# A graph network's dense layers paced by a step counter of their own instead of by the edge phases

### What does this kernel compute?

```python
edge_index = jnp.stack([src, dst])
x = _layernorm(x + _L0_gnn_ref(x, src, dst, ...))                       # attention, 4 heads, gated skip, PReLU
x = _layernorm(x + _L1_gnn_ref(x, edge_index, edge_weight, ...))        # max pooling of relu(x[src] * w @ P)
x = _layernorm(x + _L2_gnn_ref(x, edge_index, edge_type_9, 50000, ...)) # sum of messages, GRU cell
x = _layernorm(x + _L3_gnn_ref(x, edge_index, ...))                     # two GAT rounds with self loops
```

### Which lines change?

`d` no longer starts again with each phase. It counts up once from 0 to 257, at a rate that each phase is given by the value at its end (`D_END`). A layer's items start at 0, 49, 100, 151 and 200 on that counter. The last stages of a layer therefore fall into the first steps of the next phase, where calls for them are added, ahead of that phase's own calls. Phase a0 has two steps fewer. All operations, tiles and waits are as before.

```diff
-        TE = {"a0": EG + 6, "b0": EG + 8, "e1": EG + 7, "e2": EG + 5, "a3": EG + 5, ...}
-        D4_TICKS = 58
-        plan = []
+        TE = {"a0": EG + 4, "b0": EG + 8, "e1": EG + 7, "e2": EG + 5, "a3": EG + 5, ...}
+        D_END = {"a0": 49, "b0": 98, "e1": 148, "e2": 197, "a3": 228, "b3": 228, "a4": 258, "b4": 258}
+        plan, d0 = [], 0
         for ph in ("a0", "soft0", "b0", "e1", "e2", "a3", "soft3", "b3", "a4", "soft4", "b4"):
-            n = TE.get(ph, 1)
-            for tau in range(n):
-                d = (tau + n * (ph == "a4")) * D4_TICKS // (2 * n) if ph in ("a3", "a4") else tau
-                plan.append((ph, tau, d))
+            if ph[0] == "s":
+                plan.append((ph, 0, d0))
+                continue
+            for tau in range(TE[ph]):
+                plan.append((ph, tau, d0 + (tau + 1) * (D_END[ph] - d0) // TE[ph] - 1))
+            d0 = D_END[ph]
...
 # SyncE
                 elif ph == "b0":
+                    d_st(0, d - 6)
+                    d_ld(0, d)
                     b0_ld(tau)
                     b0_st(tau - 8)
-                    d_ld(1, d)
-                    d_st(1, d - 6)
+                    d_ld(1, d - 49)
+                    d_st(1, d - 55)
                     b0_ld2(tau - 3)
                 elif ph == "e1":
-                    d_ld(2, d)
+                    d_ld(1, d - 49)
+                    d_st(1, d - 55)
+                    d_ld(2, d - 100)
                     e1_ld(tau)
                     e1_st(tau - 7)
-                    d_st(2, d - 5)
+                    d_st(2, d - 105)
...
 # GpSimd
                 elif ph == "e1":
+                    d_rsp(1, d - 53)
                     e1_g(tau)
-                    d_np(2, d - 2)
-                    d_rsp(2, d - 3)
+                    d_np(2, d - 102)
+                    d_rsp(2, d - 103)
                     e1_rs(tau - 3)
...
 # TensorE
                 elif ph == "e2":
+                    d_T(2, d - 100)
+                    d_P0(2, d - 101)
+                    d_P1(2, d - 101)
+                    d_P2(2, d - 101)
+                    d_P3(2, d - 101)
                     e2_accp(tau - 2)
                     e2_gp1(tau - 3)
-                    d_Pa(3, d - 2)
+                    d_Pa(3, d - 153)
                     e2_Tx(tau - 1)
-                    d_Pb(3, d - 2)
+                    d_Pb(3, d - 153)
                     e2_T(tau)
                     e2_msgp(tau - 1)
-                    d_T(3, d)
+                    d_T(3, d - 151)
                     e2_gp0(tau - 2)
...
```

More of the change, by code:

```diff
@@ L347, in gnn_kernel @@
                         "pre": opened("soft_pre", 1), "exp": opened("soft_exp", 1), "done": opened("soft_done", 1)}
-        TE = {"a0": EG + 6, "b0": EG + 8, "e1": EG + 7, "e2": EG + 5, "a3": EG + 5, "b3": EG + 3, "a4": EG + 5, "b4": EG + 5}
-        D4_TICKS = 58
-        plan = []
+        TE = {"a0": EG + 4, "b0": EG + 8, "e1": EG + 7, "e2": EG + 5, "a3": EG + 5, "b3": EG + 3, "a4": EG + 5, "b4": EG + 5}
+        D_END = {"a0": 49, "b0": 98, "e1": 148, "e2": 197, "a3": 228, "b3": 228, "a4": 258, "b4": 258}
+        plan, d0 = [], 0
         for ph in ("a0", "soft0", "b0", "e1", "e2", "a3", "soft3", "b3", "a4", "soft4", "b4"):
-            n = TE.get(ph, 1)
-            for tau in range(n):
-                d = (tau + n * (ph == "a4")) * D4_TICKS // (2 * n) if ph in ("a3", "a4") else tau
-                plan.append((ph, tau, d))
+            if ph[0] == "s":
[4 more added lines that the diff above has]
+            d0 = D_END[ph]
         def phase_start(ph):
@@ L571, in _ @@
                 elif ph == "b0":
+                    d_st(0, d - 6)
+                    d_ld(0, d)
                     b0_ld(tau)
                     b0_st(tau - 8)
-                    d_ld(1, d)
-                    d_st(1, d - 6)
+                    d_ld(1, d - 49)
+                    d_st(1, d - 55)
                     b0_ld2(tau - 3)
                 elif ph == "e1":
-                    d_ld(2, d)
+                    d_ld(1, d - 49)
+                    d_st(1, d - 55)
+                    d_ld(2, d - 100)
                     e1_ld(tau)
                     e1_st(tau - 7)
-                    d_st(2, d - 5)
+                    d_st(2, d - 105)
                 elif ph == "e2":
-                    d_ld(3, d)
-                    d_st(3, d - 3)
+                    d_ld(2, d - 100)
+                    d_st(2, d - 105)
+                    d_ld(3, d - 151)
+                    d_st(3, d - 154)
                     e2_ld(tau)
@@ L587, in _ @@
                 elif ph == "a3":
-                    d_st(4, d - 9)
-                    d_res(4, d - 5)
+                    d_ld(3, d - 151)
+                    d_st(3, d - 154)
+                    d_st(4, d - 209)
+                    d_res(4, d - 205)
                     a3_ld(tau)
-                    d_ld(4, d)
+                    d_ld(4, d - 200)
                     a3_st(tau - 5)
@@ L759, in _ @@
                 elif ph == "b0":
-                    d_rsp(1, d - 4)
+                    d_rsp(1, d - 53)
                     b0_remaps(tau - 2)
                 elif ph == "e1":
+                    d_rsp(1, d - 53)
                     e1_g(tau)
-                    d_np(2, d - 2)
-                    d_rsp(2, d - 3)
+                    d_np(2, d - 102)
+                    d_rsp(2, d - 103)
                     e1_rs(tau - 3)
                 elif ph == "e2":
-                    d_rsp(3, d - 3)
+                    d_np(2, d - 102)
+                    d_rsp(2, d - 103)
+                    d_rsp(3, d - 154)
                     e2_g(tau)
@@ L771, in _ @@
                 elif ph == "a3":
+                    d_rsp(3, d - 154)
                     a3_g(tau - 2)
-                    d_resb(4, d - 5)
+                    d_resb(4, d - 205)
                 elif ph == "b3":
@@ L1195, in _ @@
                 elif ph == "b0":
+                    d_Pa(0, d - 2)
+                    d_Pb(0, d - 2)
+                    d_T(0, d - 1)
+                    d_dot(0, d - 2)
                     b0_agg(tau - 3)
-                    d_T(1, d - 2)
-                    d_Pa(1, d - 3)
+                    d_T(1, d - 51)
+                    d_Pa(1, d - 52)
                     b0_s(tau - 2)
-                    d_Pb(1, d - 3)
+                    d_Pb(1, d - 52)
                 elif ph == "e1":
-                    d_T(2, d)
-                    d_P0(2, d - 1)
+                    d_T(1, d - 51)
+                    d_Pa(1, d - 52)
+                    d_Pb(1, d - 52)
+                    d_T(2, d - 100)
+                    d_P0(2, d - 101)
                     e1_Tx(tau - 2)
-                    d_P1(2, d - 1)
+                    d_P1(2, d - 101)
                     e1_T(tau - 1)
-                    d_P2(2, d - 1)
+                    d_P2(2, d - 101)
                     e1_prod(tau - 1)
-                    d_P3(2, d - 1)
+                    d_P3(2, d - 101)
                     e1_F(tau - 2)
                 elif ph == "e2":
+                    d_T(2, d - 100)
+                    d_P0(2, d - 101)
+                    d_P1(2, d - 101)
+                    d_P2(2, d - 101)
+                    d_P3(2, d - 101)
                     e2_accp(tau - 2)
                     e2_gp1(tau - 3)
-                    d_Pa(3, d - 2)
+                    d_Pa(3, d - 153)
                     e2_Tx(tau - 1)
-                    d_Pb(3, d - 2)
+                    d_Pb(3, d - 153)
                     e2_T(tau)
                     e2_msgp(tau - 1)
-                    d_T(3, d)
+                    d_T(3, d - 151)
                     e2_gp0(tau - 2)
                 elif ph == "a3":
+                    d_Pa(3, d - 153)
+                    d_Pb(3, d - 153)
+                    d_T(3, d - 151)
                     a3_dots(tau - 4)
                     a3_T(tau - 3)
-                    d_Pa(4, d - 3)
-                    d_Pb(4, d - 3)
+                    d_Pa(4, d - 203)
+                    d_Pb(4, d - 203)
                     a3_Tx(tau - 2)
-                    d_T(4, d - 2)
+                    d_T(4, d - 202)
                 elif ph == "b3":
@@ L1536, in _ @@
                 elif ph == "b0":
+                    d_rs2(0, d - 5)
+                    d_w(0, d - 3)
+                    d_C(0, d - 1)
+                    d_ez(0, d - 2)
+                    d_out(0, d - 5)
+                    d_rs(0, d - 2)
                     b0_rs2(tau - 7)
@@ L1540, in _ @@
                     b0_ez(tau - 3)
-                    d_C(1, d - 2)
+                    d_C(1, d - 51)
                     b0_rs(tau - 4)
                     b0_w(tau - 5)
-                    d_out(1, d - 6)
+                    d_out(1, d - 55)
                     b0_out(tau - 7)
                 elif ph == "e1":
-                    d_out(2, d - 4)
-                    d_C(2, d)
+                    d_C(1, d - 51)
+                    d_out(1, d - 55)
```

(94 more changed lines are left out.)

### What did one profiled run look like?

How to read it: one execution, slowest core, us unless ns; L and a number is a source line. 1 busy time by engine, 2 the same in 40 slices (tenths; PEclk the granted TensorE clock), 3 DMA queues, 4 the chain that set the end, 5 groups by cost and what they waited for, 6 DMA issues and landing times.

```text
span 4718.9 us, 70414 instructions
## 1 busy us (share of the span) xinstructions
PE 3680.8 (78%) x20659; PEld 3064.5 (65%) x20954; DVE 3483.8 (74%) x12544; ACT 2277.9 (48%) x5788; POOL 2768.6 (59%) x2655
## 2 busy tenths in 40 slices
PE   4788885667667489898799999977758867767775
PEld 4788884667667466665577777757756657765554
DVE  5788888888888688988455555536666666649997
ACT  1555554365565578787344444434532235532222
POOL 4555551766666477777333333347734447748887
PEclk8777776887888799999788888977769987758887
DMA  2555553545555355554333333447746657755553
GB/s 86 175 167 166 167 166 113 161 155 161 156 158 164 117 177 190 193 190 155 119 123 126 126 126 126 126 147 255 272 155 199 203 196 270 264 173 163 162 166 118
DMA packets 357045, 781.99 MB, mean 166 GB/s; under 512 B 65026, under 2 KB 70479, under 8 KB 356540
## 3 DMA queue, kind: packets, MB, share of 16 engines
q1 hardware_dynamic: 300217, 688.55, 43.4%
q0 software_dynamic: 56448, 88.92, 6.8%
HBM read 493.54 MB, written 288.00 MB: 166 GB/s over the span
## 4 chain that ended last, share of the span: by engine, by line
PE 50%; DVE 29%; issue 9%; DMA 5%; ACT 5%; SPq 1%; POOL 1%; DVEq 0%; POOLq 0%; ACTq 0%
PE psum L811 22%; PE psum L1035 6%; PE psum L895 4%; PE psum L830 3%; DMA x<-b_f 3%; PE psum L808 3%; DVE dst L1699 2%; PE psum L868 2%; DVE du L1797 2%; PE psum L966 2%; PE psum L1024 2%; PE psum L1023 2%; DVE du L1785 2%; DVE est6b L1699 1%; DVE dw L1791 1%
## 5 line engine op out<-in xcount | busy, mean ns | idle before, releaser
L1262 ACT ACTIVATE du<-du,dsm 128x128 f32<-128x128 f32 x1568 | 623.4, 483 | 8.6 <-DVE dsm L1837 7.5
L635 POOL TENSOR_TENSOR dsm<-dsm,neg_half 128x8 f32<-128x8 f32 x147 | 244.2, 1661 | 464.9 <-DVE dsm L1708 464.9
L808 PE MATMUL psum<-split,ones_bf 128*128 128x512 bf16 (+2 forms) x1077 | 409.7, 380 | 123.5 <-DVE du L1775 60.9
L626 POOL DMA_INDIRECT e_xs<-x,src x392 | 405.7, 1035 | 144.2 <-issue 116.9
L626 POOL DMA_INDIRECT a_xs<-x,src x392 | 388.7, 992 | 130.8 <-issue 103.2
L811 PE MATMUL psum<-w,dT 128*128 128x128 f32 (+1 forms) x1568 | 428.6, 387 | 2.5
L727 POOL TENSOR_SCALAR b_diag<-ident,alpha 128x128 f32<-128x128 f32 x392 | 247.2, 648 | 277.2 <-PE psum L811 189.7
L808 PEld LDWEIGHTS psum<-split,ones_bf 128*128 128x128 bf16 x1372 | 159.8, 116 | 356.2 <-issue 181.7
L811 PE MATMUL psum<-m,dT 128*128 128x128 f32 x1568 | 284.8, 342 | 126.8 <-DVE du L1797 124.0
L1699 DVE BATCH_NORM_STATS2 dst<-psum 128x6 f32<-128x128 f32 x1176 | 255.8, 282 | 159.6 <-PE psum L811 141.1
L1035 PE MATMUL psum<-b_S,b_xs 128*128 128x256 f32 (+3 forms) x784 | 293.0, 526 | 98.2 <-issue 76.5
(11 more groups left out here) (318 smaller groups left out, 10521.8 us busy)
## 6 DMA issues: line engine op xcount, KB each, us to landing
x<-du SPq DMA_DIRECT2D x196, 512.0 KB, 2.9
dx<-x SPq DMA_DIRECT2D x196, 512.0 KB, 4.8
xdt_store<-a_xdT SPq DMA_DIRECT2D x147, 256.0 KB, 4.7
b_drow<-in_drow SPq DMA_DIRECT2D x147, 256.0 KB
b_xdT<-xdt_store SPq DMA_DIRECT2D x147, 256.0 KB
dx<-in_x SPq DMA_DIRECT2D x49, 512.0 KB, 4.1
x<-b_f SPq DMA_DIRECT2D x98, 256.0 KB, 3.9
e_xd<-x SPq DMA_DIRECT2D x98, 256.0 KB
```

What stands on the lines that cost most here:

```text
L626: gp.indirect_dma_start(out=to, out_offset=None, in_=frm, in_offset=bass.IndirectOffsetOnAxis(ap=index[:, c:c + 1], axis=0)).then_inc(s_se ...
L635: gp.tensor_tensor(sm[:, 5, :], sm[:, 4, :], neg_half[:, :], ALU.pow).then_inc(s["rs"].sem, 1)
L808: te.matmul(bank[:, 0:c1 - c0], ones_bf[:, :], split[:, which, c0:c1], start=True, stop=True)
L1262: last = sc.activation(to[:, g, :], frm[:, g, :], ACT.Identity, scale=sm[:, rs, g:g + 1], bias=sm[:, sh, g:g + 1])
```

### What were the times without the change?

| | |
|---|---|
| median of 3 runs | 4719.03 us (4715.45 to 4722.82) |
| profiled execution: its time, its span | 4720.69 us, 4718.9 us |
| busy share of the span: TensorE, its weight loads, VectorE, ScalarE, GpSimd | 78%, 65%, 74%, 48%, 59% |
| mean granted clock of TensorE | 0.829 of full speed |
| TensorE busy in 40 us in a3, from 3240, 3320 and 3440 us | 30.53, 30.54, 30.53 us |

### Faster or slower?

The kernel now needs 1.9% more time.

The changed kernel is slower: 4808.51 us (4794.75 to 4824.19, 4 runs) against 4720.85 us, a ratio of 1.0189 (1.0154 to 1.0223). The profiled execution is the longest of the four, so the two traces stand 103.5 us apart and the medians 88 us. Its page begins with

The account below looks back on a forecast made before the run. Steps were taken as bound by engines with both streams to run, which drain and refill together between phases. Idle time of 35 + 28 + 14 = 77 us, three quarters taken: 4719 - 58 = 4661 us, range 4605 to 4710.

Parts of the forecast that it names:

- idle engine time as room for work: Drain and refill steps between phases: freed dense items run there and can win the idle time, 77 us.
- 35 + 28 + 14 = 77 us: Idle time lost: VectorE about 35 us b0 to e1; TensorE about 28 e1 to e2, about 14 e2 to a3.
- full steps lighter by a tenth: Full steps: 49 dense items spread over 57, 56 or 54 steps make each lighter by about a tenth.
- The rival: Drain and refill: dense items stretch some 20 steps by 5 us each, 100 against 77, about 4742 us; slower 0.13.
- its warning: End of b0: a drain step is short now, with two dense normalisations on the chain 9.0 us apart.
- Into b0 little came back: Change into b0: nothing comes back, as the softmax still sits between the phases and stops every engine.
- the powers of GpSimd's queue and the loads of SyncE's: Between phases: they still stand behind the barrier in order; with the barrier, reason to take three quarters of 77, 58 us.
- Layer 4 changes too little to count: Layer 4 over a3 and a4: its change was taken as too small to count; no size given.

Follow-up runs that it names:

- e1: Not a follow-up run: an edge phase of the kernel; its eight sums behind the first took 101.7 us before the change and 121.4 us after.
- e2: Not a follow-up run: the edge phase after e1; first to last result took 801.7 us before the change and 788.2 us after.

### Why was the prediction wrong?

**Outcome and main cause.** A gain of 58 us to 4661 us was forecast, and the kernel took 4808.5 us, 88 us more than before. The main cause is that dense items put into the first and last steps of a phase stand in front of the edge phase's own calls in engine queues that run in order, and the edge chain there is what the next phase waits for. From the last edge sum of e1 to the first result of e2 the time went from 72.1 to 134.0 us, and the first eight results behind the first one in e1 from 101.7 to 121.4 us. With the calls in another order, and no dense step between the last scaling and store of e1, but all items still crossing the phases, those times fell to 97.7 and 99.3 us and the kernel to 4768.7 us. That is 40 of the 88 us, got back with not one crossing undone. In the traces these two places gave 58 us back and e2 gave 14, in part by its clock, while the rest of e1, a3 and the change to a3 took 18. For these two places the cause is shown; for the other 48 us it is not.

**The step that failed: idle engine time as room for work.** The forecast added up 35 + 28 + 14 = 77 us in which VectorE or TensorE stood idle at changes of phase and took them as what could be won. At the end of e1 that time was the length of a chain (scale, store, barrier, gather, transpose), not free capacity. Work added there lies between the links of the chain. From b0 to e1, where 35 us were to be won, the time between the last sum and the first went from 74.5 to 73.6 us, and the next eight sums took 19.7 us more. VectorE's idle time there, counted against 37.4 us in 40, was 35 us in the two stretches that the forecast took; after the change it is 8.5, 11.2, 25.6 and 10.4 us in four, 56 us, against 40 us in the same four before.

**The second step that failed: full steps lighter by a tenth.** Spreading the items does leave one out in every seventh to eleventh step, but a step left out saves little. In e1 three steps around such a place take 34.7 us instead of 37.3, since the pipeline of stages must fill again (17.0 us for the third). In b0 the median step stays at 15.4 us against 15.3, and a step without an item still takes 13.9 us, since a chain of selection, load, store and landing paces it, 5 us of it the store, with hardly any dense work in it. All phases together gave 23 us (6.5 in b0, 3.0 in e1 past its start, 13.6 in e2), and some 8 of the 13.6 us in e2 came from TensorE's clock: five full steps ran at a granted clock of 1.00 in 15.4 us, where the others took 17.1 us at 0.90.

**The rival.** The forecast named the right way to the other side: drain and refill steps stretched by dense items, with 100 us of cost. The cost was that: 99 us at the start of e1, from e1 to e2 and from e2 to a3, in the profiled executions, and 131 us with a3 and what follows it. That some 20 steps of 5 us came to the same number is in part luck, since the largest loss, 62 us from e1 to e2, lies for the most part (46 us) in four dense items between the last results of e1 and ahead of the first gather of e2. The 100 us were set against a gain of 77 us that was not there, so the 4742 us were too low and the chance of slower, 0.13, far too small. The drain of b0, from which the forecast read its warning, was not where the loss fell: dense normalisations came every 9.0 us on the chain before and 13.1 and 11.6 us apart after, and yet e1 began no later.

**What held.** Into b0 little came back, as said: phase a0's last logit comes 32 us earlier, and from there to the first sum of b0 it takes 29 us more, 11 of them ahead of the softmax and 18 behind it; the softmax takes 42 us as before. That the powers of GpSimd's queue and the loads of SyncE's would count was said too, but as a quarter off the gain. At the start of e1 the order of the two queues cost 27 us: with it altered alone, the eight results took 94.0 us instead of 121.4. Most of this was TensorE's wait for the dense loads, 23.0 us and then 2.6: the first four loads of layer-2 items were each issued 0.4 us behind a store that waited for an item six steps older.

**"Layer 4 changes too little to count" was wrong by its size.** Phase a3 took 10.8 us more and what follows it 21.2 us more. With layers 2 and 3 kept in their old phases a3 is back at 335.6 us (336.3 before), so its share comes from layer 3's items. Of the 21 us behind a3, 7.3 lie ahead of the softmax, which started 17.1 us behind the last a3 logit in every changed run against 9.8 before: two items of layer 4 stand there instead of one. Another 7.0 us lie in b3, which has no dense work (318.4 us from its first to its last selection, against 311.4). With the dense loads in front also in b0, and the same pace of layer 4, b3 took 307.3 us and the time behind a3 was 1242.4 us instead of 1256. So the pace of layer 4 does not explain b3, and its cause is open.

**What stays open.** With order and drain mended 48 us remain over the time before. By the traces, they stand between e2 and a3 (20 us), in a3 (21 us) and behind a3 (21 us), and between e1 and e2 (26 us, half of it up to the last e1 store and half behind the first gather), against gains of 28 us in e2 and small ones elsewhere. These were located, not taken apart. Between e2 and a3, and in a3, moving the gathers ahead gave nothing back while keeping layer 3's items in e2 gave 20 and 11 us, so there the amount of work may count and not its order.

### What carries over to other kernels?

In this kernel idle time at a change of phase was the length of a chain, and work put into it came out of the next phase's time, the more so where it stood ahead of the critical calls in a queue. Read first which chain ends the drain, and give its calls the front of each step. A left-out item in a software pipeline is worth what the steps around the gap save together, not its busy time: look for a step in the trace that already lacks one. When two layers overlap, try the new layer's loads ahead of the old layer's stores, and look at each phase's own chain before moving anything in front of it: loads and gathers in front gave 27 us at the start of e1, and loads in front cost 31 us in b0.

### What did the runs show of the hardware?

**VectorE and GpSimd.** They held each other up where dense items of layer 2 ran without much edge work between them. In the change of phase after, GpSimd's bias sums of one item and VectorE's two products of another overlap. The first two blocks show them; the third shows the products in a full step, where the bias sum starts only 0.4 us before the second product ends:

```profile
2279.94 4.38 POOL L652 TENSOR_TENSOR du<-du,rows 128x512 f32<-128x512 f32 x2 [3.71 <-DVE du L1821]
```

```profile
2281.03 2.18 DVE L1837 SCALAR_TENSOR_TENSOR dw<-dg,dw 128x1024 f32<-128x1024 f32 x1
2283.24 2.17 DVE L1838 SCALAR_TENSOR_TENSOR du<-dx,dw 128x1024 f32<-128x1024 f32 x1
```

```profile
1891.35 1.23 DVE L1837 SCALAR_TENSOR_TENSOR dw<-dg,dw 128x1024 f32<-128x1024 f32 x1
1892.61 1.22 DVE L1838 SCALAR_TENSOR_TENSOR du<-dx,dw 128x1024 f32<-128x1024 f32 x1
```

The products take 2.18 us instead of 1.22 beside the sums. Their ends follow each other as if they took turns: the first sum ends at 2282.12 us, the first product 1.08 us later, the second sum 1.12 us after that, the second product 1.09 us after that. Of the 98 such products 23 took over 1.8 us after and 7 before, and their lines' busy time rose from 126.7 to 142.0 us. The Trainium skill, page "SBUF — State Buffer", section "Who interferes with whom", says that a VectorE instruction with two SBUF inputs contends with a GpSimd instruction that reads SBUF; both products have two such inputs, and the trace agrees, with 0.96 us more for each product. In VectorE's busy time this is 15 us for these two lines; how much of the 88 us came from it was not isolated.

**TensorE's clock in e2.** Two full steps of e2 in the kernel after, as windows with the columns of the earlier trace rows:

```profile
2609.86:2626.93 17.07, 16.85 (x79) 12.20 (x79) 9.99 (x37) 7.92 (x21) 6.52 (x6) 0.90 0.41 125
2693.74:2709.16 15.42, 15.37 (x79) 11.07 (x79) 9.99 (x36) 7.92 (x21) 6.03 (x6) 1.00 0.42 131
```

TensorE is busy in almost the whole step, with 79 matmuls in both, and the step at 1.00, the upper of its two levels (2.4 GHz), is 1.65 us shorter than the one at a mean of 0.90. Before, 45 steps took 17.1 us and none 15.4; after, five took 15.4, and with the queue order altered 16, in a phase with the same items at the same steps. What brings the clock to 1.00 there and ends it is not shown by these runs.
